# Score maxima of two heads as two 64-row matmuls in two banks

## The edit

One call of `maxima` now does the units u and u + 1 and does nothing for odd u. The order of the units changes from head, piece to pair of heads, piece, head: unit u is now pair u // 6, piece u % 6 // 2, head u % 2. Each of the two matmuls takes only the 64 rows of its own head, of `qhat` and `khat` alike, and writes its own bank. Ahead of the two, TensorE waits for the reduces of all earlier units, u - 1 among them. The reduces stay where they were, one per unit, and follow the new order.

```diff
         def maxima(l, b, u, masked):
-            hu, c = u // 3, u % 3
-            j, s = hu // 2, hu % 2
+
+            if u % 2:
+                return
+            j, c = u // 6, u % 6 // 2
             n = min(MC, T - c * MC)
...
-            if u >= 2:
-                te.wait_ge(m_red[l], b * 48 + u - 1)
+                pl, v = count_before(l, b, 48, 47)
+                wait(te, m_red[pl], v)
             else:
-                pl, v = count_before(l, b, 48, 46 + u)
-                wait(te, m_red[pl], v)
-            o = mx_bank[u % 2][0:S, 0:n]
+                te.wait_ge(m_red[l], b * 48 + u)
             if masked:
-                te.matmul(o, ident[0:S, 0:S], mask_sb[:, c * MC:c * MC + n], start=True, stop=False)
-            te.matmul(o, qhat[l][:, j, s, :], khat[l][:, j, c * MC:c * MC + n],
-                      start=not masked, stop=True).then_inc(m_mm[l], 1)
+                for s in range(2):
+                    te.matmul(mx_bank[s][0:S, 0:n], ident[0:S, 0:S], mask_sb[:, c * MC:c * MC + n], start=True, stop=False)
+            for s in range(2):
+                r = slice(64 * s, 64 * s + 64)
+                te.matmul(mx_bank[s][0:S, 0:n], qhat[l][r, j, s, :], khat[l][r, j, c * MC:c * MC + n],
+                          start=not masked, stop=True).then_inc(m_mm[l], 1)
...
         def reduce_unit(l, b, u):
-            hu, c = u // 3, u % 3
-            j, s = hu // 2, hu % 2
+            j, c, s = u // 6, u % 6 // 2, u % 2
             h, jj = j // 4, j % 4
             ve.wait_ge(m_mm[l], b * 48 + u + 1)
```

## The program it belongs to

```python
Q = Q.reshape(B, S, NUM_HEADS, HEAD_DIM).transpose(0, 2, 1, 3)
K = K.reshape(B, T, NUM_HEADS, HEAD_DIM).transpose(0, 2, 1, 3)
scores = jnp.einsum('bhsd,bhtd->bhst', Q, K) * scale
attn = jax.nn.softmax(scores, axis=-1)      # subtracts the maximum over the 1444 keys
ctx = jnp.einsum('bhst,bhtd->bhsd', attn, V)
```

## Baseline

| what | before |
|---|---|
| time, median of 3 runs | 5965.3 us (5963.18 to 5971.62) |
| the profiled execution's own time | 5966.75 us |
| its span in the profile | 5965.0 us |
| TensorE matmul busy | 4602.2 us (77%) |
| TensorE weight load busy | 3350.1 us (56%) |
| VectorE busy | 3650.7 us (61%) |
| ScalarE busy | 2485.0 us (42%) |
| GpSimd busy | 3128.6 us (52%) |
| mean granted TensorE clock, of full speed | 0.858 |

### One profiled run, no edit

One profiled execution on the slowest core, in us unless ns is written; L12 is line 12 of the kernel. 1 busy time (PEld: TensorE's weight loads), 2 busy tenths in 40 slices (PEclk: granted clock), 3 DMA queues, 4 the chain that ended last, 5 costly groups with the idle time before them and its releaser, 6 DMA issues.

```text
span 5965.0 us, 148230 instructions
## 1 busy us (share of the span) xinstructions
PE 4602.2 (77%) x47997; PEld 3350.1 (56%) x48185; DVE 3650.7 (61%) x6751; ACT 2485.0 (42%) x5133; POOL 3128.6 (52%) x3450
## 2 busy tenths in 40 slices
PE   2268888888888888888888888888888876099993
PEld 1136666666666666666666666666666654066662
DVE  6757776667666676666666666666676756311113
ACT  0144544444444444444444444444444443122220
POOL 1226665666555565555555555555565655511115
PEclk8579998899898898888889888889898886599995
DMA  3363333333333333333333333333333322311113
GB/s 76 123 153 71 71 71 71 71 71 72 72 75 78 74 77 74 74 73 73 71 71 71 75 71 75 71 71 71 71 75 71 70 48 75 142 42 39 37 38 94
DMA packets 385130, 442.72 MB, mean 74 GB/s; under 512 B 103072, under 2 KB 358616, under 8 KB 380232
## 3 DMA queue, kind: packets, MB, share of 16 engines
q1 hardware_dynamic: 373608, 394.03, 29.8%
q10 hardware_dynamic: 3520, 18.48, 1.0%
q0 software_dynamic: 7200, 19.67, 1.0%
HBM read 177.39 MB, written 92.57 MB: 45 GB/s over the span
## 4 chain that ended last, share of the span: by engine, by line
POOL 29%; issue 28%; PE 23%; DVE 8%; SPq 5%; DMA 3%; POOLq 1%; ACT 1%; DVEq 0%; ACTq 0%
POOL rest L1173 26%; PE bank L911 6%; PE bank L925 3%; PE bank L708 3%; DVE mx L1324 3%; PE bank L686 2%; SPq L503 2%; PE bank L641 2%; SPq L468 2%; PE bank L681 1%; POOL xd_dram L1239 1%; PE bank L660 1%; POOL arena L1250 1%; PE bank L776 1%; DMA khat<-k_parts 1%
## 5 line engine op out<-in xcount | busy, mean ns | idle before, releaser
L1173 POOL TENSOR_TENSOR rest<-probs 128x400 bf16<-128x400 f32 x3072 | 2744.1, 907 | 2054.1 <-ACT probs L968 2051.3
L1324 DVE TENSOR_REDUCE mx<-bank 100x1 f32<-100x482 f32 (+1 forms) x3072 | 1939.2, 653 | 1312.1 <-PE bank L708 1301.8
L968 ACT ACTIVATE probs<-bank 128x400 f32<-128x400 f32 x3072 | 1537.0, 503 | 2384.1 <-PE bank L641 2328.2
L708 PE MATMUL bank<-khat,qhat 128*100 128x482 bf16 (+1 forms) x3072 | 1300.8, 434 | 578.2 <-DVE mx L1324 383.9
L641 PE MATMUL bank<-qhat,khat 128*128 128x200 bf16 x6144 | 1135.8, 270 | 177.2 <-issue 95.1
L660 PE MATMUL bank<-v_mem,probs 128*128 128x33 bf16 (+1 forms) x12288 | 1209.8, 184 | 43.9 <-POOL rest L1173 41.0
L662 PE MATMUL bank<-v_mem,rest 128*128 128x33 bf16 (+1 forms) x12288 | 1178.3, 179 | 0.0
L660 PEld LDWEIGHTS bank<-v_mem,probs 128*128 128x128 bf16 (+1 forms) x12288 | 976.1, 100 | 213.4 <-POOL rest L1173 82.9
L662 PEld LDWEIGHTS bank<-v_mem,rest 128*128 128x128 bf16 (+1 forms) x12288 | 878.1, 100 | 57.8 <-issue 6.5
L641 PEld LDWEIGHTS bank<-qhat,khat 128*128 128x128 bf16 x6144 | 619.3, 108 | 509.4 <-issue 248.2
L708 PEld LDWEIGHTS bank<-khat,qhat 128*100 128x100 bf16 x3072 | 390.2, 130 | 719.9 <-DVE mx L1324 502.1
(11 more groups left out here) (242 smaller groups left out, 4148.9 us busy)
## 6 DMA issues: line engine op xcount, KB each, us to landing
khat<-k_parts SPq DMA_DIRECT2D x1152, 128.0 KB, 5.3
c_dram<-c_parts SPq DMA_DIRECT2D x32, 1536.0 KB, 6.6
c_parts<-c_dram SPq DMA_DIRECT2D x96, 512.0 KB, 4.1
ctx_t<-in_ctxT SPq DMA_DIRECT2D x32, 1444.0 KB, 6.0
v_mem<-in_mask ACTq DMA_DIRECT2D x32, 564.1 KB
arena<-in_w SPq DMA_DIRECT2D x24, 640.0 KB, 5.5
xd_dram<-mask_sb SPq DMA_DIRECT2D x1, 11040.0 KB
arena<-xd_dram SPq DMA_DIRECT2D x86, 128.0 KB, 2.1
```

Source lines behind the costliest of these rows:

```text
L708: te.matmul(o, qhat[l][:, j, s, :], khat[l][:, j, c * MC:c * MC + n], start=not masked, stop=True).then_inc(m_mm[l], 1)
L968: nc.scalar.activation(probs[:, g % 4, 0:4 * S], sc_bank[g % 2][:, 0:4 * S], ACT.Exp).then_inc(exp_done[l], 1)
L1173: po.tensor_tensor(rest[:, g % 4, 0:4 * S], probs[:, g % 4, 0:4 * S], hi, ALU.subtract).then_inc(res_done[l], 1)
L1324: ve.tensor_reduce(mx3[:, h, s * 4 + jj, c:c + 1], mx_bank[u % 2][0:S, 0:min(MC, T - c * MC)], AX.X, ALU.max).then_inc(m_red[l], 1)
```

## A guess before measuring

It took TensorE and VectorE holding each other up around the maxima as the bound. Costs of 80 and 198 us, some 280 us, were about halved: 5965 + 145 = 6110 us, range 5940 to 6280 us.

## Timing with the edit

The edit cost 4.9% of the run time.

The changed kernel takes 6261.9 us (median of 4 runs, 6245.58 to 6284.94) against 5968.5 us before, measured with it: a ratio of 1.0489, 95% interval 1.0449 to 1.0529, or 293 us slower. The profiled execution took 6284.94 us; its span is 6283.2 us.

A forecast was written before the change was run, and what follows sets the result against it.

The forecast's parts named there:

- a pair needs both banks free: Maxima in the batch loop: a later VectorE ends both reduces, then waits out a matmul of about 0.43 us; 198 us.
- 3 pairs in 10: Estimated share of maxima pairs where VectorE is the later engine and waits out a matmul: 460 x 0.43 = 198 us.
- the ratio of two idle times: Idle ahead of maxima matmuls (TensorE, 384 us) to idle ahead of reduces (VectorE, 1302 us), used as the share of pairs.
- the discount: Batch loop: about half of some 280 us was to vanish in waits already there, neither engine being full; 145 us added.
- some 280 us in sum: Predicted cost around the maxima before any discount: 80 us on TensorE and 198 us for needing both banks free.
- 80 us on TensorE: Loss on TensorE alone at the maxima pairs: 310 us for row-shape changes against 230 us saved by streaming together.
- 310 us for changes of row shape: Each 64-row pair between 128-row matmuls has two changes, about 0.10 us each: 1536 x 0.20 = 310 us.
- 230 us for running side by side: Saving at the maxima pairs from streaming together, some 0.15 us per pair: 1536 x 0.15 = 230 us.
- low-clock stretches would save twice the streaming: Part of the opposite case: with the entry change hidden, 77 us saved, about 5890 us; faster by over 0.2%: chance 0.20.
- two matmuls on separate rows stream together: Maxima pair on TensorE: the second matmul costs about 0.20 us, of which some 0.15 us may go per pair.

## Afterwards

### Why the prediction was wrong

The main cause of the measured outcome is the wait for both banks. The 64-row matmuls are a second cause, not much smaller, and the two overlap. With pairs over all 128 rows and one wait per bank, the kernel took 5992.6 us against 5980.0 us before, so the new order costs 13 us. The wait for both banks (the joint wait) added to that gave 6196.3 us, 205 us more. The 64 rows added to it without the joint wait gave 6160.5 us, 174 us more. Both together are the changed kernel, 293 us above the one before. Taken in this order, each from ratios to the kernel before on the same chip, the steps are 13 + 205 + 74 = 292 us, and with the 64 rows first 13 + 174 + 105 = 292 us. Either way the joint wait is the larger, by 31 us; by the intervals of the ratios this difference is uncertain by some 25 us.

- The prediction said that a pair needs both banks free, so that a matmul which used to run beside a reduce is now waited out. The direction was right, and so was this mechanism. It was priced at 198 us, as 3 pairs in 10 times 0.43 us, and the joint wait alone measured 205 us. That the sizes agree is in part luck. The 3 in 10 was the ratio of two idle times, which counts no pairs. Over 128 rows TensorE stood for a reduce 681 times with the joint wait and 693 times with one wait per bank; what grew was the average, from 0.74 to 1.01 us.
- The step that failed is the discount: of some 280 us in sum, "about half should vanish in waits that are there anyhow, since neither engine is full", which gave 145 us. The joint wait and the 64 rows cost 279 us together, where half of the sum would have been 140 us. That neither engine is full was true, with TensorE's matmuls busy for 76% and VectorE for 59% of the changed kernel, but it made no slack here. The joint wait put both engines into the chain of waits that ends with the last instruction: the shares of TensorE and VectorE in it rose from 23% and 8% to 49% and 23%, and with the joint wait over 128 rows they are 44% and 22%. Undiscounted, the sum would have given 6245 us, where 6262 us were measured; by the point above and the next one, that closeness is in part luck too.
- The prediction had the 64 rows cost 80 us on TensorE, 310 us for changes of row shape less 230 us for running side by side. Both prices were read about rightly. One change was put at 0.10 us. In two kernels with a short matmul of 2 columns added ahead of each unit, the next matmuls started 0.11 and 0.13 us after the one in front where the short one was over 64 rows, and 0.03 and 0.04 us where it was over 128: 0.08 to 0.09 us more per change. The Trainium skill, TensorEngine Tiling (Array Packing), section Key Properties, says that a change of the tiling mode drains TensorE; the trace agrees in that the matmul behind such a change starts later, by these 0.08 to 0.09 us. But around a pair the two prices cancel or better. From the matmul before the pair to the scores after it, where TensorE came without idle time, it took 0.45 us with 64 rows and with 128 at full clock, and 0.70 against 0.84 us at half clock. So this term does not explain the 174 us of the 64 rows (74 us beside the joint wait), and that 74 lies next to 80 is luck.
- What the sum put at nothing is the granted clock, which stood in it only as a hope, that low-clock stretches would save twice the streaming. It fell from 0.858 to 0.796, and it falls with 64-row matmuls in any order: it was 0.812 with single units over 64 rows, and 0.809 with pairs and one wait per bank, against 0.872 for the same pairs over 128 rows. The score matmuls, which no kernel changed, take 249 to 251 ns at full clock and 361 to 368 ns at half clock in the kernel before, the changed one and the four between them. But with one wait per bank 14% of them fall at half clock over 128 rows and 32% over 64, and with the joint wait 20% and 36%. With the joint wait the maxima matmuls were busy for 302 us less over 64 rows than over 128, yet TensorE's matmuls in all for 85 us more (4764.2 against 4679.7 us). What was saved in the maxima was given back in the other matmuls.
- That two matmuls on separate rows stream together was right. The pair took 0.41 us at full clock, and TensorE went on after 0.33 us, where the pair over 128 rows held it for 0.44 us. With the joint wait this is no gain in time, because what comes next is a wait for VectorE, whose reduces take 652 ns each as before. The Trainium skill, TensorEngine Tiling (Array Packing), section PSUM Bottleneck, says that tiling speeds up TensorE but not the emptying of PSUM; this case is one, as the reduces took 1939.2 us before and 1943.5 us after.

What stays open: that the price of the 64-row pairs is the price of the lower clock is argued from what is left, not measured, as no kernel had 64-row maxima at the old clock. It is said of pairs alone. Single units over 64 rows, with 6157.8 us, pay for their changes of shape as well (0.44 us per unit in place of 0.25 at full clock), and the short matmuls over 64 rows cost 258 us more than those over 128 with the clock nearly kept (0.837 against 0.853). Why the two causes overlap by 100 us was not looked into, and no run shows why the clock falls with the 64 rows.

### What to carry to other kernels

Two banks that are filled and emptied by two engines are a double buffer only as long as each has its own wait. Filling both under one wait made the two engines take turns, and here it cost 3.4% over 128 rows and 1.8% over 64. Such a wait is not to be discounted because the two engines have slack: here both had it, and over 128 rows the wait still cost 205 us. Look at whether an engine would stand still while the other works. A single pair of narrow matmuls between full-height ones pays a change of shape on the way in and out. Here that took all that running side by side saved at full clock (0.45 us with 64 rows and with 128), and left 0.14 us at half clock. Look at the granted clock too: the kernel with such pairs spent 2341 us at half clock, against 1536 us with the same pairs over 128 rows, and was slower for all that its pairs saved.

### What the runs showed of the hardware

- A change between matmuls over 128 and over 64 rows holds the next one up by about 0.08 to 0.09 us at full clock, and 6144 of them cost 258 us in a kernel whose TensorE was not full, with the granted clock at 0.837 in place of 0.853.
- Weight loads for 128 rows started 0.21 us ahead of their matmul behind a matmul over 128 rows, and together with it behind one over 64 rows. With single units over 64 rows the issue time ahead of these loads was 451.9 us, against 248.2 us.
- Matmuls over half the rows lowered the granted clock. With the same pairs in the same order and one wait per bank it was 0.872 over 128 rows and 0.809 over 64, and with one wait for both banks 0.856 and 0.796. The longer idle times of that wait moved it far less (0.872 to 0.856, 0.809 to 0.796).
- Two matmuls of 480 columns over separate 64 rows and into separate banks took 0.41 us together at full clock, and two of 482 columns 0.64 us in a stretch where the granted clock was half (0.50 by the windows view of 2803 to 2804 us). Two over 128 rows took 0.61 us at full clock and 1.02 us at half clock.
